# A decoder layer on eight cores: bias product of 96 rows, and the opening's weight splits placed anew

## The edit

The bias product takes 96 rows in place of 64: three blocks of 32 rows hold high gates, high gates again and low gates against high be, low be and high be, all fp32r. The operand be is loaded and split once, during the first entry, and not once per entry. The gates' two parts are made by three more DVE instructions per entry. In the opening, fewer pieces are split ahead of the first group (6 in place of 9), three DVE splits go between and behind the row maxima of the second group, POOL takes two pieces of DVE's and puts one of its own between the two key sums, a reciprocal goes behind the exchange of the first query rotation, the first two pieces are loaded from ACT's queue, and 15 more identity products run on PE (9 behind the opening's projections, 6 between the two halves of the first scores). New semaphores are left out below.

```diff
@@ -34,11 +34,13 @@
 GROUP_SLOTS = HG
 DRAIN = (16, 20)
 GATE_STEPS = 8
+GATE_PIECES = GATE_STEPS + 2
+THREE = 96
 STATS = HG
-FIRST = {29: 1, 30: 1, 31: 2, 32: 5}
-LATER = {3: 2, 5: 2, 6: 1, 7: 2, 9: 1, 10: 1, 13: 2, 14: 1, 15: 1, 17: 2, 18: 1, 19: 1, 21: 1, 22: 1,
+FIRST = {29: 1, 30: 1, 31: 2, 32: 2}
+LATER = {1: 2, 3: 2, 4: 1, 5: 2, 6: 1, 7: 1, 9: 1, 10: 1, 13: 2, 14: 2, 15: 1, 17: 2, 18: 1, 19: 1, 21: 1, 22: 1,
          23: 1, 25: 1, 26: 1, 27: 1, 29: 2, 30: 1, 31: 1, 33: 2, 34: 1, 35: 1}
 WHOLE = sum(FIRST.values())
 PIECES = WHOLE + sum(LATER.values())
@@ -126,14 +128,24 @@
 OPENING_BUSY = (10, 4)
+HEADS_BUSY = (9, 6)
+
 FIRST_BUSY = {"L2": 10, "Q": 7, "scores": 7}
 BEHIND_ROTATION = 3
+BETWEEN_MAXIMA = (8, 9)
+
+BEHIND_MAXIMA = 10
+
+BY_SCALAR_QUEUE = (0, 1)
+
+BETWEEN_KEY_SUMS = 2
+
 OPENING_LOADS = 14
 AT = {
-    "pool splits": [2, 4, 5, 8, 9],
+    "pool splits": [2, 4, 5, 6, 7],
     "residual 3": 2,
     "statistics 3": 3,
     "norm 3": 4,
@@ -151,15 +163,6 @@
 }
-LOW_LATER = {6: (0, 0), 7: (0, 0), 8: (0, 1)}
-
-
-def low_splits(b, s):
-
-    return [j for j in splits(b, s) if j not in LOW_LATER and j != BEHIND_ROTATION] + \
-           [j for j, at in LOW_LATER.items() if at == (b, s)]
-
-
 def moved_at(b):
     return AT["first x to x1" if b == 0 else "x to x1"]
@@ -215,10 +218,13 @@
         ct_hi, ct_lo = sb("ct_hi", [P, NC, T], F32R), sb("ct_lo", [P, NC, T], F32R)
         rope = sb("rope", [P, 2, NC, T])
+        with nc.sbuf_tensor("be_in", [THREE, D], F32) as be_in:
+            pass
         xf_hi, xf_lo = sb("xf_hi", [P, NC, T], F32R), sb("xf_lo", [P, NC, T], F32R)
+        with nc.sbuf_tensor("gates_area", [P, 3, T], F32R) as gates_area:
+            pass
         swap = sb("swap", [P, 2, NC, T])
-        be_sb = xn[0:HD, 0, 0:D]
-        gatesT, bout_sb = swap[0:HD, 1, 0, 0:T], swap[:, 1, 1, 0:D]
+        gatesT, bout_sb = gates_area[0:THREE, 2, :], swap[:, 1, 1, 0:D]
@@ -254,6 +260,8 @@
         g_first = g_logit = g_prob
         g_second = g_exp
         gates = sb("gates", [P, NT, E])
+        gates_three = sb("gates_three", [P, NT, THREE])
+        be_three = sb("be_three", [THREE, D], F32R)
         waiter = sb("waiter", [P, 1])
         def bank(name):
...
@@ -550,7 +559,7 @@
             for t, loaded in enumerate((first_tile_in, x_loaded.sem)):
                 sp.dma_start(x_in[:, t, :], x_d[0, t * P:(t + 1) * P, :]).then_inc(loaded, 16)
             for j in range(PIECES):
-                if stage_before(j) is None and j < OPENING_LOADS:
+                if stage_before(j) is None and j < OPENING_LOADS and j not in BY_SCALAR_QUEUE:
                     load_piece(j)
                 if j == 1:
                     sp.dma_start(cos_sb[:], cos_d).then_inc(small_in, 16)
@@ -570,20 +579,14 @@
                         for j in range(OPENING_LOADS, PIECES):
                             if stage_before(j) is None:
                                 load_piece(j)
-                        for dst, src in ((wg_f[:], wg_d.rearrange("(c p) e -> p c e", p=P)), (iota_sb[:], iota_d)):
+                        for dst, src in ((wg_f[:], wg_d.rearrange("(c p) e -> p c e", p=P)), (iota_sb[:], iota_d),
+                                         (be_in[:], be_d)):
                             sp.dma_start(dst, src).then_inc(gate_in, 16)
                     for kind, g, off in PLAN.get(s, ()):
                         if kind == "K" and g == NG and exists(b, 0):
                             sp.wait_ge(query_rotated.sem, query_rotated.at(b, 0, NG))
                             sp.dma_start(bout_sb, bout_d.partition_broadcast(P)).then_inc(bout_loaded.sem, 16)
-                        if kind == "L2" and exists(b, -1):
-                            if exists(b, 0):
-
-                                sp.wait_ge(xs_turned.sem, xs_turned.at(b, 0, 2))
-                            else:
-                                sp.wait_ge(end_turned, NT)
-                            sp.dma_start(be_sb, be_d).then_inc(be_loaded.sem, 16)
                         if kind == "BI" and b < B - 1 and exists(b, -1):
                             sp.wait_ge(bias_added.sem, bias_added.at(b, -1, 1))
@@ -689,14 +692,15 @@
             def turn_gates(ps):
                 for t in range(NT):
-                    last = nc.tensor.transpose(ps[0:E, t * P:(t + 1) * P], gates[:, t, :], ident[:])
+                    last = nc.tensor.transpose(ps[0:THREE, t * P:(t + 1) * P], gates_three[:, t, :],
+                                               ident[:])
                 last.then_inc(gates_turned.sem, 1)
             def bias_product(ps):
                 for t in range(NT):
                     last = nc.tensor.matmul(ps[:, t * D:(t + 1) * D], gatesT[:, t * P:(t + 1) * P],
-                                            be_sb, start=True, stop=True)
+                                            be_three[:], start=True, stop=True)
                 last.then_inc(bias_done.sem, 1)
             def unit(b, s, n):
@@ -744,11 +748,11 @@
                         last = gate_logits(ps, t)
                     last.then_inc(logits_done.sem, 1)
                 elif kind == "GT":
-                    pe.wait_ge(gate_step.sem, gate_step.at(b, off, GATE_STEPS))
+                    pe.wait_ge(gate_step.sem, gate_step.at(b, off, GATE_PIECES))
                     turn_gates(ps)
                 elif kind == "BI":
                     pe.wait_ge(gatesT_ready.sem, gatesT_ready.at(b, off, 1))
-                    pe.wait_ge(be_loaded.sem, be_loaded.at(b, off, 1))
+                    pe.wait_ge(be_split, 2)
                     bias_product(ps)
                 else:
                     j, t = divmod(g, NT)
@@ -757,10 +761,10 @@
                             pe.wait_ge(sem, count)
                     tile_product(ps[:], t, we_hi, we_lo, 2 * j * D, 2 * D).then_inc(expert_done.sem, 1)
-            def keep_busy(n):
+            def keep_busy(n, ps=head_ps[2]):
                 for _ in range(n):
-                    nc.tensor.matmul(head_ps[2][:, 0:P], ident[:], ident[:], start=True, stop=True)
+                    nc.tensor.matmul(ps[:, 0:P], ident[:], ident[:], start=True, stop=True)
             def opening():
@@ -771,6 +775,7 @@
                     dim_half(OPENING_BANKS[j][0][:, 0:T], xs_hi, xs_lo, 1, 0, j).then_inc(opening_projected, 1)
                     wait_projection(-1, "Q", 0)
                     dim_half(OPENING_BANKS[j][1][:, 0:T], xs_hi, xs_lo, 0, 0, j).then_inc(opening_projected, 1)
+                keep_busy(HEADS_BUSY[0], wo_ps)
             def deferred_expert(g):
@@ -820,11 +825,10 @@
                     else:
                         tile_product(ps[:], t, we_hi, we_lo, 2 * j * D, 2 * D).then_inc(end_expert, 1)
                     if n == GATES_AFTER:
-                        pe.wait_ge(gate_step.sem, gate_step.at(B, -1, GATE_STEPS))
+                        pe.wait_ge(gate_step.sem, gate_step.at(B, -1, GATE_PIECES))
                         turn_gates(unit_ps[1])
                     if n == BIAS_AFTER:
                         pe.wait_ge(gatesT_ready.sem, gatesT_ready.at(B, -1, 1))
-                        pe.wait_ge(be_loaded.sem, be_loaded.at(B, -1, 1))
                         bias_product(unit_ps[0])
             def scores(b, g):
@@ -840,6 +844,8 @@
                 for c in range(NC):
                     if (b, g) == (0, 0):
+                        if c:
+                            keep_busy(HEADS_BUSY[1], wo_ps)
                         pe.wait_ge(opening_query, 4 * (c + 1))
                         pe.wait_ge(opening_key_sum, c + 1)
                     before = HG * g + 2 * c + 2 - HG
@@ -933,6 +939,9 @@
         @block.scalar
         def _(act):
+            for j in BY_SCALAR_QUEUE:
+                act.dma_start(staged(j), STAGES[j][0]) \
+                    .then_inc(stage_in[stage_of(j)], 16)
             act.wait_ge(consts, 1)
             nc.scalar.activation(row_sum[:, 0, :], neg_half[:], ACT.Exp)
@@ -1040,6 +1049,8 @@
                     elif begins and g == NG:
                         n, (kind, h, off) = now.pop(0)
                         unit(b, bank_of(b, s, n)[:], kind, h, off)
+                    if (b, g) == (0, 1):
+                        split_piece(BEHIND_MAXIMA)
                     if begins:
                         exponentials(b, g, 2)
                         exponentials(b, g, 3)
@@ -1056,10 +1067,12 @@
                     for n, (kind, h, off) in now:
                         unit(b, bank_of(b, s, n)[:], kind, h, off)
                     for j in splits(b, s):
-                        split_piece(j)
+                        if j != BEHIND_MAXIMA:
+                            split_piece(j)
                 if b == 0:
-                    act.wait_ge(gate_in, 32)
+                    act.wait_ge(gate_in, 48)
                     nc.scalar.activation(wg_both[:, :, 0:E], wg_f[:], ACT.Copy).then_inc(wg_split, 1)
```

(77 more changed lines are left out.)

## The computation

```python
x = x + attn(layernorm(x), Wq, Wk, Wv, Wo)              # 16 heads of 64, rotary on q and k, softmax
x = x + xattn(layernorm(x), ctx, mask, Wq, Wkv, Wout, bout)   # 16 heads of 64, a mask by query row
x = x + ffn(layernorm(x), Wg, We, be)

def ffn(hidden_states, Wg, We, be):                     # 8 experts of 256x256, top 2
    x = hidden_states.reshape(T, H)
    probs = jax.nn.softmax(x @ Wg, axis=-1)
    top_vals, top_idx = jax.lax.top_k(probs, TOP_K)
    gates = top_vals / jnp.sum(top_vals, axis=-1, keepdims=True)
    expert_out = jnp.einsum('th,ehd->etd', x, We) + be[:, None, :]
    sel = expert_out[top_idx, tok, :]
    out = jnp.sum(gates[..., None] * sel, axis=1)
```

## Where the time went without the edit

| | before |
|---|---|
| time, median (lowest to highest of 3) | 463.88 us (462.81 to 515.0) |
| the profiled execution's own time | 462.8 us |
| its span (slowest core; cores 459.1 to 460.9) | 460.9 us |
| busy PE / DVE / ACT / POOL, share of span | 96% / 73% / 60% / 37% |
| chain that ended last, by engine | PE 67%, DVE 14%, ACT 10%, issue 3%, DMA 3% |
| granted PE clock, cores | 0.992 to 0.996 |

### Profiler output for the unedited kernel

The page is one execution under the profiler, slowest core; times in us unless marked ns, Lnnn a source line. Parts: engine busy times, 40 slices in busy tenths (PEclk is TensorE's granted clock), DMA queues, the critical chain, the costliest instruction groups (busy, mean ns, idle before and its releaser), DMA issues.

```text
span 460.9 us, 9835 instructions; the slowest of 8 cores (459.1 to 460.9 us)
## 1 busy us (share of the span) xinstructions
PE 442.8 (96%) x3578; PEld 382.5 (83%) x3578; DVE 336.9 (73%) x1023; ACT 277.6 (60%) x812; POOL 170.7 (37%) x172
## 2 busy tenths in 40 slices
PE   7789999899999999999999999999999999999997
PEld 7668889698888887988888877888988887888775
DVE  4799856778998667766788776667778857665477
ACT  2668755888865641767666661577665681677710
POOL 1644611442554520343454530334445440333300
PEclk9899999999999999999999999999999999999999
DMA  6994430000000000000000000000000000000000
GB/s 138 222 297 112 114 93 23 26 1 24 2 1 1 13 2 6 20 30 25 0 3 1 13 0 7 2 27 20 24 2 0 2 13 3 6 1 2 1 29 23
DMA packets 13840, 15.32 MB, mean 33 GB/s; under 512 B 2016, under 2 KB 11232, under 8 KB 13792
## 3 DMA queue, kind: packets, MB, share of 16 engines
q1 hardware_dynamic: 13792, 14.70, 12.1%
HBM read 13.65 MB, written 1.05 MB: 32 GB/s over the span
## 4 chain that ended last, share of the span: by engine, by line
PE 67%; DVE 14%; ACT 10%; issue 3%; DMA 3%; SPq 2%; POOL 1%; DVEq 0%; ACTq 0%
PE unit_ps L655 13%; PE oT_ps L878 10%; PE head_ps L850 9%; PE head_ps L862 8%; ACT probs L1017 7%; PE unit_ps L638 7%; PE wo_ps L901 6%; PE unit_ps L665 4%; PE head_ps L665 2%; DVE w_lo L1074 2%; DMA landing<-dram_sq 2%; DVE probs L1161 2%; SPq L547 2%; DVE swap L1190 1%; DVE norm L1104 1%
## 5 line engine op out<-in xcount | busy, mean ns | idle before, releaser
L1511 POOL TENSOR_TENSOR probs<-probs,inv_sum 128x512 f32<-128x512 f32 x128 | 131.4, 1043 | 184.3 <-DVE inv_sum L1146 183.5
L1008 ACT ACTIVATE pT<-head_ps 128x512 f32<-128x512 f32 x128 | 68.3, 601 | 39.5 <-PE head_ps L862 39.2
L1017 ACT ACTIVATE probs<-probs,neg_max 128x256 f32<-128x256 f32 x128 | 63.4, 497 | 30.7 <-DVE probs L1161 30.7
L1017 ACT ACTIVATE probs<-head_ps,neg_max 128x256 f32<-128x256 f32 x128 | 59.0, 482 | 19.1 <-DVE neg_max L1154 19.1
L862 PE MATMUL head_ps<-ident,probs 128*128 128x128 f32 x512 | 63.9, 273 | 1.9 <-POOL probs L1511 1.9
L878 PE MATMUL oT_ps<-pT,v_sb 128*64 128x256 f32 x512 | 62.4, 386 | 0.7 <-ACT v_sb L961 0.7
L1161 DVE TENSOR_SCALAR_CACHE_REDUCE probs<-head_ps,mask_add 128x256 f32<-128x256 f32 x128 | 54.0, 477 | 10.2 <-PE head_ps L850 10.2
L862 PEld LDWEIGHTS head_ps<-ident,probs 128*128 128x128 f32 x512 | 56.9, 141 | 4.2 <-POOL probs L1511 3.5
L655 PE MATMUL unit_ps<-xs_hi,w_lo 128*128 128x256 f32 x180 | 53.9, 299 | 0.2
L878 PEld LDWEIGHTS oT_ps<-pT,v_sb 128*64 128x64 f32 x512 | 33.9, 136 | 22.6 <-issue 6.2
L655 PE MATMUL unit_ps<-xs_hi,w_hi 128*128 128x256 f32 x180 | 50.9, 283 | 0.0
(11 more groups left out here) (217 smaller groups left out, 1098.8 us busy)
## 6 DMA issues: line engine op xcount, KB each, us to landing
landing<-dram_we SPq DMA_DIRECT2D x8, 256.0 KB, 3.4
landing<-dram_ckv SPq DMA_DIRECT2D x7, 256.0 KB, 8.3
landing<-dram_so SPq DMA_DIRECT2D x4, 256.0 KB, 8.7
landing<-dram_cq SPq DMA_DIRECT2D x4, 256.0 KB, 6.1
landing<-dram_co SPq DMA_DIRECT2D x4, 256.0 KB, 6.1
xn<-dram_ctx SPq DMA_DIRECT2D x4, 256.0 KB, 2.8
x_in<-dram_x SPq DMA_DIRECT2D x3, 256.0 KB, 2.9
layer_out<-x SPq DMA_DIRECT2D x3, 256.0 KB, 2.2
```

The lines of the kernel that those rows point to most:

```text
L1008: nc.scalar.activation(flat(pT[:, hl, :, :]), head_ps[hl][:], ACT.Copy).then_inc(pT_ready.sem, 1)
L1017: last = nc.scalar.activation(dst, src, ACT.Exp, bias=neg_max[:, hl, t:t + 1], scale=1.0 if g < NG else -1.0, accum_out=row_sum[:, hl, t:t ...
L1511: nc.gpsimd.tensor_tensor(weights, weights, inv_sum[:, hl, :].unsqueeze(2).to_broadcast([P, NT, T]), ALU.mult).then_inc(probs_ready.sem, 1)
```

## Timing with the edit

Run time stayed within half a per cent, down by 0.31%.

| | before | after |
|---|---|---|
| time, median of 20 runs (lowest) | 463.94 us (462.65) | 462.75 us (460.19) |
| ratio after / before | | 0.9969, 95% interval 0.9955 to 0.9982 |
| span of the profiled execution, cores | 459.1 to 460.9 us | 456.4 to 459.5 us |
| busy PE / DVE / ACT / POOL | 96 / 73 / 60 / 37% | 97 / 74 / 60 / 38% |

The kernel is faster by 0.31%, about 1.4 us, where 5.6 us were forecast. Medians hold a few executions in which one die ran at a lower clock; the ratio leaves them out.

The account below looks back on a forecast made before the run. From 34.5 us on PE's own work was taken to set the pace; before that, others hold PE up. 463.9 us less 3.0 us for the opening and 2.6 us for the bias gave 458.3 us, range 454.8 to 462.0 us.

Parts of the forecast that it names:

- the last entry: End of the kernel: DVE's additions end the chain with three more instructions ahead, so little bias gain was counted there.
- The slower case: Splits between second-group maxima, POOL's splits and identity products together outweigh the bias, giving 465 us; slower by over 2%: 0.03.
- The opening's sum: Before 34.5 us: PE's idle 2.87 + 1.93 us plus 1.3 us of clock, 6.1 us; half taken, 3.0 us.
- the wait for a landing: Opening: the chain of waits runs through the landing of a piece that ACT splits ahead of the first exponentials.
- Moving the splits: Opening: five DVE splits, 3.01 us, leave the front of the row maxima; three go between or behind, two to POOL.
- The bias term: Bias product on PE: 1.06 us per entry falls to 0.27 us, saving 0.79 us in each of four entries; 2.6 us in all.

## Review

### Why the prediction was wrong

**Right:** the bias product saves PE time in every entry, in a stretch that PE paces. Little was to be had in the last entry. The slower case was not what happened: three splits in the second group's maxima, POOL's added splits and the identity products (matrix products whose result nothing reads) do not together make the kernel slower; it came out 0.31% faster.

**Where the 4.2 us went.** The forecast was 5.6 us, 3.0 us for the opening and 2.6 us for the bias; 1.4 us were measured. About 1.2 us of the gap are the first two weight loads, whose effect on x was left out. About 1.5 us are an opening sum twice too large even without them (0.9977 with the bias part alone, 0.9944 with everything but those loads: 1.5 us, not 3.0 us). About 1.5 us are the bias.

**A cost left out, the largest that one line of the change makes: the first two weight loads on ACT's queue.** I gave the opening 3.0 us and had no term for what these loads do to x. They share the DMA engines with x in the first microseconds: on one core x takes 3.8 us to land instead of 2.6 us, on the mean of the eight its second half has landed at 5.19 us instead of 3.93 us, the normalised x reaches its low part at a mean of 9.25 instead of 8.15 us, and on five of eight cores PE then runs at the lower clock somewhere between 8 and 14 us. Four of them show it as a granted clock of 0.57 to 0.66 from 8 to 12 us, the slowest core only as products of 0.41 instead of 0.28 us. With only these loads put back on SP's queue, the kernel took 460.34 us at a ratio to the kernel before of 0.9944 instead of 0.9969, and entry 0's second norm began 1.6 us earlier. That alone turns an opening worth 2.0 us at 70 us into one worth 0.4 us.

**The opening's sum added idle PE time and clock as if PE paced it.** I took half of 2.87 + 1.93 us of idle time and 1.3 us of clock, from the slowest core alone. The 1.93 us, from 23 to 34.5 us, were that core's own: the other seven idled 0.04 to 0.95 us there, and only on that core did the second group's maxima come 13.56 us behind the first's, against 11.3 to 11.5 us. So the wait for a landing that I read as the opening's pace was in the main one core's. Nor did the clock matter where I priced it. With the bias part and the identity products put into the kernel before, PE's clock stayed at 1.00 from 12 to 24 us on every core, where it had fallen on all eight, and that gained nothing: 0.9984, against 0.9977 with the bias part alone. DVE, busy 10.26 of the 11.2 us between the two groups on the core looked at, set the pace there. With the splits moved as well, the same products were worth 0.0013 (0.9957 without, 0.9944 with them), since without them the second group came 10.6 to 12.0 us behind the first on the six cores whose clock fell and 9.7 us on the two whose clock stayed up. A filled gap is not a used one: from 11.5 to 23 us PE went from 8.63 to 11.50 busy us, and 3.77 us of that are products that nothing reads.

**Moving the splits worked, but smaller.** I counted them as leaving the front of the second group's maxima. They did: where the clock stays up these maxima come 9.7 us behind the first group's, against 11.3 us with the splits still in front, and in the changed kernel they begin 1.4 us earlier although the rows start 1.06 us late. Part was returned. The third group's maxima came 12.40 us behind the second's, 11.71 us before, since three splits now lie inside the second group. And DVE's key sum ahead of the second group's scores, 0.69 us long before on every core, takes 1.3 to 1.6 us with the loads undone, because POOL adds and splits at the same time. On core 5 of that kernel, DVE first, then POOL:

```profile
22.84 1.58 DVE L1230 TENSOR_TENSOR k_sb<-rope,swap 128x512 f32<-128x512 f32 x1
22.60 1.27 POOL L1556 TENSOR_TENSOR q_sb<-rope,swap 128x512 f32<-128x512 f32 x1
23.83 1.72 POOL L1548 TENSOR_TENSOR w_lo<-v_sb,w_hi 128x512 fp32r<-128x512 f32 x1
```

The Trainium skill, page "SBUF — State Buffer", section "Who interferes with whom", says that DVE and GpSimd share one port pair under an exclusive lock, and that a DVE instruction with two inputs in SBUF, as this sum has, contends with a GpSimd instruction that reads SBUF; the trace agrees, with 0.69 us alone and 1.58 us beside POOL. Splits and bias part together, without the products and with the loads on SP's queue, gave 0.9957, so the splits were worth 0.0020, 0.9 us. That step also holds POOL's split between the key sums and the reciprocal behind the exchange; no run takes these apart.

**The bias term, 0.79 us an entry, was mis-sized, and its one-time price left out.** On PE the product did fall from 1.06 to 0.24 us. The stretches that hold one bias product got shorter by 0.61, 0.51 and 0.58 us and the end by 0.4 us: 2.1 us, not 2.6 us. Against it stands the single split of the operand, 0.41 us on DVE directly ahead of the next entry's first row maxima, which begin 0.56 us later for it; that stretch is 0.54 us longer. Why 0.2 us of each entry's 0.8 us don't arrive was not tried; the two transposes of the gates, which now turn 96 columns instead of 8, start 0.15 us apart instead of 0.11 us, which is only a small part. The bias part alone on the kernel before took 462.16 us, ratio 0.9977: 1.1 us.

The steps on the kernel before, in order, by ratio and by the mean span of the eight cores: bias -0.0023 and -1.40 us, splits -0.0020 and -0.81 us, identity products -0.0013 and -0.75 us, loads on ACT's queue +0.0025 and +1.24 us: together -0.0031 and -1.72 us. Each ratio has an interval of 0.0012 to 0.0018 to either side, so the ratios alone do not separate every step from nothing. The mean spans do it better: their standard errors are 0.06 to 0.21 us. The products' step also shows in entry 0's second norm, 68.46 us with them and 70.10 us without, but that overstates it: the low part of x was 0.43 us later in the second execution, which was the slowest of its kernel, while the first was the fastest of its own. The step of the loads was seen twice (0.0025 across chips, 0.0028 and 1.20 us on one).

### What to carry to other kernels

Before a load goes to another queue so as to start earlier, ask whose bytes it will share the first microseconds with: here two weight pieces delayed the one input that everything waits for. Price PE's idle time and its clock only where PE is what the next step waits for; where another engine paces, filling the gaps buys nothing until that engine's work has moved. Look at all cores before a wait is priced: the slowest one can have a wait of its own. A one-time preparation in front of the row maxima is paid in full (0.41 us of work, 0.56 us of delay); a place where its engine has slack should be cheaper, which was not tried.

### What the hardware showed that I had not expected

- Identity products placed directly in front of the scores, in the chain of waits for 2.01 and 1.54 us, cost nothing: without them the first maxima began 8.70 us behind the low part of x, with them 8.72 us; with the two loads on SP's queue it was 8.31 and 8.37 us.
- The clock's fall differs from core to core in one execution. With the splits moved but neither the products nor the loads on ACT's queue, cores 3 and 7 stayed at 1.00 throughout and the other six fell to between 0.50 and 0.60 from 16 to 20 us. With the products put in as well all eight stayed at 1.00 up to 36 us.
- A lowered clock early can be made by a late input: in the changed kernel PE was busy 4.01 of the first 8 us ahead of a clock of 0.57, and with the loads on SP's queue 5.92 us ahead of 1.00, on the same core number.
- A clock column of 1.00 can hide a lowered clock. The slowest core of the changed kernel has no record below 1.00 in its whole span, yet its products of 256 columns took 0.41 us up to 13.9 us and 0.28 us behind that, as they do on other cores at 0.50 and 1.00. The length of a known product is the check.
